# Experts in pairs on halves of the array with bias products on ScalarE, and rows of ones by transfer: two stages of an eight-core kernel

## The chip, the cores and the metric

One Trainium2 chip, all 8 cores, one launch. The metric is the device time in microseconds (us) of the slowest core. Each core computes 512 of the 4096 output rows, but repeats the first three layers for all rows, in an order of its own, so that the cores exchange nothing.

## What is computed

Four layers, each added to x (4096 x 128). `ln` is a layer norm without weights.

```python
x = x + _L0_gnn_ref(ln(x), ...)      # masked softmax over 4096 x 4096 adjacency, weights from f1[i] + f2[j]
x = x + _L0_ffn_ref(ln(x), ...)      # the layer that the change rebuilds
x = x + _L1_gnn_ref(ln(x), ...)      # masked attention, 2 heads of 64, 4096 x 4096
x = x + _L1_ffn_ref(ln(x), ...)      # causal attention of experts, then a small feed-forward

def _L0_ffn_ref(x, ...):             # B, A = 2048, 8 in the source; here 4096 rows
    shared = relu(relu(x @ sW1 + sb1) @ sW2 + sb2) @ sW3 + sb3          # 128 -> 128 -> 128 -> 128
    # four experts, e = 0..3: 128 -> 128 -> 64 -> 128
    all_out[e] = relu(relu(x @ eW1[e] + eb1[e]) @ eW2[e] + eb2[e]) @ eW3[e] + eb3[e]
    gates = softmax(x @ gW + gb)     # of the four, the two largest, softmax over these two
    return shared + sum_e coef[e] * all_out[e]                          # coef is 0 for two experts of a row
```

## The kernel before, in words

`build` calls the stages one after the other; each is a `Block` with one program per engine, and at its end all engines meet. Semaphores with wait_ge order everything within a block; an engine's instructions run in the order in which they are written. The 4096 rows are 32 tiles of 128 (NT), 8 chunks of 512 (NC). X, the running sum, stays in SBUF.

**`stage_moe` (L611 to L805)** is the feed-forward of layer 2. `stage_layernorm` runs first, with the stage's 14 weight transfers on SP (`load`, L657), and leaves the transposed rows YT. Then, in one block: GpSimd (POOL) sets H2 to ones (L681), since row 64 of H2 carries the experts' bias, and adds sb3 to all of X (L683). TensorE (PE) multiplies the 32 tiles by gW (L689). VectorE (DVE) works out the gates, the two largest and `coef` in some 40 small instructions (L765 to L786). Meanwhile PE, ScalarE (ACT) and DVE go through 8 chunks of 5 units (u = 0 is the shared network, 1 to 4 the experts): `first` (L701) one product 128x512 into a bank of p1; ACT's relu with bias to H1 (L742); `second` (L709) one product with 64 columns of weights (128 for u = 0) into p2; relu to H2 (L749); `third` (L716) four products, one per tile, of 65 rows (64 hidden and the row of ones, which meets eb3 in row 64 of W3) into p3; DVE adds coef times the result to X, tile by tile (L797, L799). p1, p2, p3, H1 and H2 have two buffers each. All of it is fp32. At the end of each chunk DVE takes its statistics for the next layer norm (L96).

**`stage_graph_attention` (L808 on)** splits q and k into fp16 high and low parts. Its first block (L891 to L965), after a layer norm, is called the projection block below: PE makes 32 units of 512 columns (L913), in turns of 8 of q and 8 of k for each head, in a ring of 4 buffers (`pe.wait_ge(los, n - PP + 1)`, L912); ACT writes the high part (L934, or L936 and L937 for k), DVE the low one (L948, L951), and after every second unit DVE turns one piece of the adjacency, 128x1024 int32 of 512 KB, into a bf16 mask (L857). SP reads the pieces ahead in four buffers (L849). POOL fills constants at the same time (L904): one16, the column of ones of V, then rows 64 to 95 of qB and of kB with zeros (8192 elements a row), rows 64 and 65 of kB with ones, and parts of We. The block ends with the values (L919, L940, L958) and their column sums (L925).

The second block does the attention for 8 chunks by an order of the work that `schedule` (L985) writes out. Each score product has three parts in one bank: kA with qA on 128 rows (L1229), kB with qB on 96 rows (L1231), of which 64 and 65 carry minus the row maximum (written by DVE in `row`, L1108) against the ones and 66 to 95 are zero, and the mask (L1234). The row maxima use two products on 64 rows, one in the upper and one in the lower half of the array (L1188, L1189).

## Time and profile before

| what | us |
|---|---|
| median of 3 runs (lowest, highest) | 1979.71 (1975.26, 1981.2) |
| the profiled execution's own time | 1981.3 |
| its span, slowest of 8 cores (fastest) | 1979.5 (1965.3) |
| PE, DVE, ACT, POOL busy | 1688.6, 1489.1, 1035.1, 1001.8 |

The profile is of core 0, the slowest. Its span is 1.8 us below the time of that execution. The stages follow one another, so the share of an engine over the whole span tells little: what counts is which engine the others wait for within a stage. On core 0 the stages are: graph layer 1 to 475.4 us, layer norm and gates to 505, the experts to 626.8, layer norm to 642, the projection block to 709.4, the attention to 1527, layer 4 to the end. In such a profile idle time is given with what ended it ("releaser"), and the granted TensorE clock as a share of 2.4 GHz: 1.00 or 0.50 are its two levels.

### The profile page before, as it was taken

Reading aid. Unit: us, or ns where it says so; the run is one execution under the profiler, and the core shown is the slowest. Engines: PE = TensorE matmul, PEld = TensorE weight load, DVE = VectorE, ACT = ScalarE, POOL = GpSimd, SP = SyncE. Lnnn points to the kernel's source line nnn. Section 1 sums busy time; section 2 is a strip of 40 time slices with the busy share of each in tenths; the row PEclk is TensorE's granted clock in tenths of the full one; section 3 lists DMA queues with packets and bytes.
Section 4 is the critical chain, followed back from the end, with each engine's and each line's share of the span. In section 5 each row is a group of like instructions: output and inputs, shape, how many; then the busy total and the mean of one; then the engine's idle time right before and its main releaser. Section 6 shows DMA issues by size and latency. Waiting matters only on the chain. (4 is left out here: it accounts for less than half of the span.)

```text
span 1979.5 us, 36537 instructions; the slowest of 8 cores (1965.3 to 1979.5 us)
## 1 busy us (share of the span) xinstructions
PE 1688.6 (85%) x13628; PEld 1060.5 (54%) x13628; DVE 1489.1 (75%) x2813; ACT 1035.1 (52%) x1791; POOL 1001.8 (51%) x813
## 2 busy tenths in 40 slices
PE   3688888888998757999999999999997779999992
PEld 3688888788555223444444444444454436666661
DVE  4688889985445877888888787878723688888875
ACT  0244444444344514766776767677775534444451
POOL 0388778875100403545555555555553436666670
PEclk9888889988898767999999999999999879999995
DMA  6455555530001502323232222323100310000000
GB/s 205 160 169 160 164 165 170 169 94 17 1 0 18 169 11 75 97 75 97 77 96 86 86 88 85 97 75 102 60 1 11 91 30 1 1 2 1 1 1 10
DMA packets 49475, 149.32 MB, mean 75 GB/s; under 512 B 10034, under 2 KB 13874, under 8 KB 49172
## 3 DMA queue, kind: packets, MB, share of 16 engines
q1 hardware_dynamic: 48724, 145.42, 24.3%
q8 instruction: 109, 1.79, 0.4%
q0 software_dynamic: 576, 1.57, 0.3%
q14 instruction: 66, 0.54, 0.1%
HBM read 141.60 MB, written 0.26 MB: 72 GB/s over the span
## 5 line engine op out<-in xcount | busy, mean ns | idle before, releaser
L1058 POOL TENSOR_TENSOR ga_probs_lo<-ga_probs,ga_probs_hi 128x512 f16<-128x512 f32 x336 | 399.5, 1202 | 450.6 <-ACT ga_probs_hi L1170 450.5
L1167 ACT ACTIVATE ga_probs<-ga_pt 128x512 f32<-128x512 f32 x512 | 306.8, 599 | 249.2 <-PE ga_pt L1234 246.6
L369 POOL TENSOR_TENSOR gat_logits<-gat_logits,gat_nm 128x512 f32<-128x512 f32 x240 | 323.1, 1380 | 113.8 <-DVE gat_logits L407 113.8
L1077 DVE CUSTOM_DVE_ANT_0 ga_junk<-ga_pm,ga_nm 128x1024 bf16<-128x1024 f32 x256 | 311.5, 1217 | 47.4 <-PE ga_pm L1189 41.3
L1170 ACT ACTIVATE ga_probs_hi<-ga_pt 128x512 f16<-128x512 f32 x512 | 306.3, 598 | 0.9 <-PE ga_poB L1260 0.9
L1528 POOL TENSOR_TENSOR sa_probs_lo<-sa_probs 128x1024 f16<-128x1024 f32 (+2 forms) x192 | 217.0, 1144 | 140.6 <-ACT sa_probs L1654 140.2
L510 PE MATMUL gat_po<-gat_V,gat_probs 128*128 128x129 f32 x2048 | 277.9, 292 | 0.4 <-ACT gat_probs L467 0.4
L467 ACT ACTIVATE gat_probs<-gat_logits,gat_f2s 128x512 f32<-128x512 f32 x256 | 182.5, 721 | 157.7 <-PE gat_po L510 78.8
L510 PEld LDWEIGHTS gat_po<-gat_V,gat_probs 128*128 128x128 f32 x2048 | 256.6, 203 | 3.0 <-ACT gat_probs L467 2.2
L1654 ACT ACTIVATE sa_probs<-sa_pt 128x1024 f32<-128x1024 f32 (+15 forms) x256 | 159.6, 624 | 177.9 <-PE sa_pt L1599 176.4
L1234 PEld LDWEIGHTS ga_pt<-identb,ga_nm 128*128 128x128 bf16 x2048 | 159.0, 98 | 123.5 <-issue 2.2
L1229 PE MATMUL ga_pt<-ga_qA,ga_kA 128*128 128x512 f16 x512 | 195.5, 382 | 17.2 <-ACT ga_probs_hi L1170 16.3
L407 DVE SCALAR_TENSOR_TENSOR gat_logits<-gat_pr,gat_f2s,gat_rows 128x512 f32<-128x512 f32 x256 | 180.5, 737 | 25.4 <-ACT gat_rows L459 23.6
L1234 PE MATMUL ga_pt<-identb,ga_nm 128*128 128x128 bf16 x2048 | 198.9, 219 | 0.0
L1231 PE MATMUL ga_pt<-ga_qB,ga_kB 96*128 96x512 f16 x512 | 196.0, 383 | 0.0
L1244 PE MATMUL ga_poA<-ga_probs_hi,ga_V 128*128 128x512 f16 x512 | 194.8, 381 | 0.7 <-ACT ga_probs_hi L1170 0.5
L1137 DVE TENSOR_TENSOR ga_probs_lo<-ga_probs,ga_probs_hi 128x512 f16<-128x512 f32 x176 | 137.4, 780 | 73.7 <-ACT ga_probs_hi L1170 73.4
L857 DVE TENSOR_SCALAR ga_nm<-ga_adj 128x1024 bf16<-128x1024 int32 x128 | 123.0, 961 | 40.9 <-DMA ga_adj<-in_adj 32.7
L564 DVE TENSOR_SCALAR gat_nm<-gat_adj 128x1024 bf16<-128x1024 int32 x128 | 135.2, 1059 | 13.2 <-DMA gat_adj<-in_adjT 13.1
L1257 PE MATMUL ga_poB<-ga_probs_lo,ga_V 128*32 128x512 f16 x1024 | 138.3, 384 | 3.4 <-DVE ga_probs_lo L1137 1.7
L1259 PE MATMUL ga_poB<-ga_probs_lo,ga_V 128*1 128x512 f16 x512 | 135.7, 379 | 0.0
L1260 PE MATMUL ga_poB<-ga_probs_hi,ga_V 128*1 128x512 f16 x512 | 135.7, 379 | 0.0
(313 smaller groups left out, 2970.2 us busy)
## 6 DMA issues: line engine op xcount, KB each, us to landing
gat_adj<-in_adjT SPq DMA_DIRECT2D x128, 512.0 KB, 5.0
ga_adj<-in_adj SPq DMA_DIRECT2D x128, 512.0 KB, 3.8
in2T<-in_inlayer2T SPq DMA_DIRECT2D x1, 2048.0 KB, 10.9
sa_KS<-sa_khi SPq DMA_DIRECT2D x16, 128.0 KB, 2.4
sa_QS<-sa_qhi POOLq DMA_DIRECT2D x8, 128.0 KB, 3.7
sa_KS<-sa_klo SPq DMA_DIRECT2D x8, 128.0 KB, 2.4
sa_causA<-in_causal_rows SPq DMA_DIRECT2D x1, 512.0 KB
sa_QS<-sa_qlo POOLq DMA_DIRECT2D x4, 128.0 KB, 4.1
```

What stands on the lines that cost most here:

```text
L369: pool.tensor_tensor(L[:, u % LS], L[:, u % LS], NM[:, c % 2, j], ALU.add).then_inc(masked_pool, 1)
L467: nc.scalar.activation(Pr[:, u % PSL], L[:, u % LS], ACT.Exp, bias=g.f2s[:, 0, j:j + 1]).then_inc(probs, 1)
L510: mm = nc.tensor.matmul(po[:, c % 2, t, 0:D + 1], Pr[:, u % PSL, t * P:(t + 1) * P], g.V[:, j, :], start=(j == 0 and t % 2 == 0), stop=Fal ...
L1058: pool.tensor_tensor(Pl[:, n % HSL], Pr[:, n % PSL], Ph[:, n % HSL], ALU.subtract).then_inc(lows_pool, 1)
L1077: dve.tensor_tensor_reduce(junk[:], pm[:, i % 2], NM[c % 2][:, q // 4, keys], 1.0, -2 * BIG, ALU.add, ALU.max, mx[:, h, q // 4, q % 4:q % ...
L1167: nc.scalar.activation(Pr[:, n % PSL], pt[:, n % 2], ACT.Exp).then_inc(probs, 1)
L1170: nc.scalar.activation(Ph[:, n % HSL], pt[:, n % 2], ACT.Exp).then_inc(highs, 1)
L1229: nc.tensor.matmul(pt[:, n % 2], kA[:, h, j * P:(j + 1) * P], qA[:, h, queries], start=True, stop=False, skip_group_check=True)
L1231: nc.tensor.matmul(pt[:, n % 2], kB[:, h, j * P:(j + 1) * P], qB[:, h, queries], start=False, stop=False, skip_group_check=True)
L1234: mm = nc.tensor.matmul(pt[:, n % 2, t * P:(t + 1) * P], NM[c % 2][:, t, j * P:(j + 1) * P], k.identb[:], start=False, stop=(t == CT - 1), ...
L1244: nc.tensor.matmul(poA[:], V[:, j, h, 0:2 * DH], Ph[:, n % HSL], start=(j == 0), stop=(j == NT - 1), skip_group_check=True)
L1528: eng.tensor_tensor(Pl[:, u % PSL, :, o:OWN], Pr[:, u % PSL, :, o:OWN], high(u, o), ALU.subtract).then_inc(done, 1)
```

## The change

Two stages are changed, and nothing else.

**Experts.** Two experts share the array. `second_pair` writes expert u into partitions 0 to 63 of p2 and its partner into 64 to 127 (column halves of the array); one relu of 128 rows serves both. `third_pair` reads rows 0 to 63 and 64 to 127 of H2 (row halves), tile by tile in turn, into two banks of p3. The bias eb3 leaves the products: ACT multiplies eb3, copied to all partitions, by coef for each tile and expert (`bias_share`), 16 products of 128x128 per chunk, one chunk ahead, and POOL adds them to X, 4 additions of 128x512 per chunk. H1 has five buffers, H2 three; p3 has four banks, whose last one holds the gates' products first. SP has 17 transfers instead of 14. DVE copies b2 together first; it takes the last statistics of two chunks at the end, since POOL serves chunk 0 last.

**Projection block.** kB and qB have 66 rows instead of 96. POOL no longer fills them: it fills one row pair of 512 ones, and SP, once that is done, copies it by two transfers over rows 64 and 65 of kB, ahead of its reads of the adjacency. Rows 66 to 95 don't exist any more, so nothing is filled there.

```diff
 def stage_moe(k, a, Y, YT):
+    PLACE = {1: 0, 2: 1, 3: 2, 4: 3, 0: 4}
+    PAIRS = ((1, 2), (3, 4))
+    BANKS = 4
+    BASE_ORDER = (*range(1, NC), 0)
...
+        H1 = k.sb(ctx, "moe_H1", [P, U, CW], F32)
+        H2 = k.sb(ctx, "moe_H2", [P, 3, CW], F32)
+        share = k.sb(ctx, "moe_share", [P, 2, N_EXP, CT, D], F32)
...
+        p3 = k.ps(ctx, "moe_p3", [P, BANKS, CT, P])
+        pg = p3[:, BANKS - 1, 0].rearrange("p (t e) -> p t e", e=N_EXP)
             def _(pool):
-                pool.memset(H2[:], 1.0).then_inc(ones_ok, 1)
                 pool.wait_ge(loaded, 16 * n_loads)
-                pool.tensor_tensor(k.X[:], k.X[:], b3[:].unsqueeze(1).broadcast_to([P, NT, D]), ALU.add).then_inc(based, 1)
+                pool.tensor_tensor(k.X[:], k.X[:], b3[:].unsqueeze(1).broadcast_to([P, NT, D]), ALU.add).then_inc(shared_b, 1)
+                pool.wait_ge(shared_b, 1)
+                for n, c in enumerate(BASE_ORDER):
+                    x = k.X[:, c * CT:(c + 1) * CT]
+                    if c == 0:
+                        pool.wait_ge(added, CT * U)
+                    for e in range(N_EXP):
+                        pool.wait_ge(parts, CT * (N_EXP * n + e + 1))
+                        pool.wait_ge(summed, N_EXP * n + e)
+                        pool.tensor_tensor(x, x, share[:, n % 2, e], ALU.add).then_inc(summed, 1)
             def _(pe):
+                def first(c, u):
+                    f = c * U + PLACE[u]
+                    if f >= 2:
+                        pe.wait_ge(r1, f - 1)
+                    nc.tensor.matmul(p1[:, f % 2], W1[:, u], YT[:, c * CW:(c + 1) * CW], start=True, stop=True).then_inc(h1, 1)
+                def second_pair(c, i):
+                    s = 3 * c + i
+                    pe.wait_ge(r1, c * U + PLACE[PAIRS[i][1]] + 1)
+                    if s >= 2:
+                        pe.wait_ge(r2, s - 1)
+                    for half, u in enumerate(PAIRS[i]):
+                        mm = nc.tensor.matmul(p2[half * E:(half + 1) * E, s % 2], W2[:, u - 1], H1[:, PLACE[u]], start=True, stop=True)
+                    mm.then_inc(h2, 1)
+                def second_shared(c):
+                    s = 3 * c + 2
+                    pe.wait_ge(r1, (c + 1) * U)
+                    pe.wait_ge(r2, s - 1)
+                    nc.tensor.matmul(p2[:, s % 2], W2s[:], H1[:, PLACE[0]], start=True, stop=True).then_inc(h2, 1)
+                def third_pair(c, i):
+                    b = c * U + 3 * i
+                    pe.wait_ge(r2, 3 * c + i + 1)
+                    if b + 1 >= BANKS:
+                        pe.wait_ge(added, CT * (b + 2 - BANKS))
+                    if c == 0 and i == 1:
+                        pe.wait_ge(read, 1)
+                    for t in range(CT):
+                        for half in range(2):
+                            rows = slice(half * E, (half + 1) * E)
+                            mm = nc.tensor.matmul(p3[:, (b + half) % BANKS, t], H2[rows, i, t * P:(t + 1) * P], W3[rows, i],
+                                                  start=(t == 0), stop=True, skip_group_check=True)
+                    mm.then_inc(h3, 1)
+                def third_shared(c):
+                    b = c * U + 2
+                    pe.wait_ge(r2, 3 * (c + 1))
+                    if b >= BANKS:
+                        pe.wait_ge(added, CT * (b + 1 - BANKS))
+                    for t in range(CT):
+                        mm = nc.tensor.matmul(p3[:, b % BANKS, t], H2[:, 2, t * P:(t + 1) * P], W3s[:], start=(t == 0), stop=True,
+                                              skip_group_check=True)
+                    mm.then_inc(h3, 1)
...
-                    first(0)
-                    for u in range(U):
-                        if u + 1 < U:
-                            first(u + 1)
-                        second(u)
-                        if u >= 1:
-                            third(u - 1)
-                    third(U - 1)
+                for c in range(NC):
+                    first(c, 1)
+                    first(c, 2)
+                    if c >= 1:
+                        third_shared(c - 1)
+                    first(c, 3)
+                    second_pair(c, 0)
+                    first(c, 4)
+                    if c >= 1:
+                        third_pair(c - 1, 1)
+                    first(c, 0)
+                    third_pair(c, 0)
+                    second_pair(c, 1)
+                    second_shared(c)
+                third_shared(NC - 1)
+                third_pair(NC - 1, 1)
             def _(act):
+                def relu1(c, u):
+                    act.wait_ge(h1, c * U + PLACE[u] + 1)
+                    if c >= 1:
+                        act.wait_ge(h2, 3 * (c - 1) + (3 if u == 0 else (u + 1) // 2))
+                    nc.scalar.activation(H1[:, PLACE[u]], p1[:, (c * U + PLACE[u]) % 2], ACT.Relu, bias=b1[:, u:u + 1]).then_inc(r1, 1)
+                def relu2(c, i):
+                    act.wait_ge(h2, 3 * c + i + 1)
+                    if c >= 1:
+                        act.wait_ge(h3, 3 * (c - 1) + (1, 3, 2)[i])
+                    nc.scalar.activation(H2[:, i], p2[:, (3 * c + i) % 2], ACT.Relu, bias=b2[:, i:i + 1]).then_inc(r2, 1)
+                def bias_share(n, e):
+                    if n >= 2:
+                        act.wait_ge(summed, N_EXP * (n - 2) + e + 1)
+                    for t in range(CT):
+                        j = BASE_ORDER[n] * CT + t
+                        nc.scalar.activation(share[:, n % 2, e, t], eb3[:, e], ACT.Copy, scale=coef[:, j, e:e + 1]).then_inc(parts, 1)
...
+                act.wait_ge(paired, 2)
+                for c in range(NC):
+                    relu1(c, 1)
+                    relu1(c, 2)
+                    if c >= 1:
+                        bias_share(c, 0)
+                    relu1(c, 3)
+                    relu2(c, 0)
+                    relu1(c, 4)
+                    if c == 0:
+                        act.wait_ge(w_in, 1)
+                        nc.scalar.activation(sm[:, 3], sm[:, 3], ACT.Exp).then_inc(w_out, 1)
+                    else:
+                        bias_share(c, 1)
+                    relu1(c, 0)
+                    if c >= 1:
+                        bias_share(c, 2)
+                    relu2(c, 1)
+                    relu2(c, 2)
+                    if c == 0:
+                        act.wait_ge(weighed, 1)
+                        for e in range(N_EXP):
+                            bias_share(0, e)
+                    else:
+                        bias_share(c, 3)
...
             def _(dve):
+                for c in range(NC):
+                    if c >= 1:
+                        dve.wait_ge(summed, N_EXP * (BASE_ORDER.index(c) + 1))
+                    add(c, 0, 1, 3 * c + 1)
+                    add(c, 1, 2, 3 * c + 1)
+                    add(c, 2, 0, 3 * c + 2)
+                    add(c, 3, 3, 3 * c + 3)
+                    add(c, 4, 4, 3 * c + 3)
+                    dve.wait_ge(added, CT * U * (c + 1))
+                    if c == NC - 1:
+                        dve.wait_ge(summed, N_EXP * NC)
+                        k.tile_stats(dve, range(CT))
+                    if c >= 1:
+                        k.tile_stats(dve, range(c * CT, (c + 1) * CT))
 def stage_graph_attention(k, a):
-    KB = DH + 32
+    KB = DH + 2
...
+            ones_row = k.sb(ctx, "ga_ones_row", [2, CW], F16)
             def _(sp):
+                    sp.wait_ge(filled, 3)
+                    for h in range(H):
+                        sp.dma_start(kB[DH:KB, h].rearrange("p (c n) -> p c n", n=CW),
+                                     ones_row[:].unsqueeze(1).broadcast_to([2, NC, CW])).then_inc(late, 16)
                     for n in range(QN):
                         read_adj(sp, n, n % AS, staged[n % AS])
-                    sp.wait_ge(late, 16 * 7)
+                    sp.wait_ge(late, 16 * (7 + H))
                 @block.gpsimd
                 def _(pool):
                     for n, (tile, value) in enumerate((
-                            (one16[:], 1.0), (V[:, :, :, 2 * DH:2 * DH + 1], 1.0), (qB[DH:KB], 0.0), (kB[DH:KB], 0.0),
-                            (kB[DH:DH + 2], 1.0), (We2[:, :, :, D:D + 1], 0.0), (We[0:DH, :, :, D:D + 1], 0.0),
+                            (one16[:], 1.0), (V[:, :, :, 2 * DH:2 * DH + 1], 1.0), (ones_row[:], 1.0),
+                            (We2[:, :, :, D:D + 1], 0.0), (We[0:DH, :, :, D:D + 1], 0.0),
                             (We[DH:BR], 0.0), (We[DH:DH + 1, :, :, D:D + 1], 1.0), (We[BR - 1:BR, :, :, D:D + 1], 1.0))):
                         pool.memset(tile, value).then_inc(filled, 1)
                         pool.wait_ge(filled, n + 1)
```

Names in the rows below: moe_p is p1, p2 or p3, moe_W is W1, W2 or W3.

TensorE, the experts' stage. Before, from the third product of `first` in a chunk to the third of `third`:

```order
-L701 MATMUL moe_p<-moe_YT,moe_W 128x512
-L709 MATMUL moe_p<-moe_H,moe_W 64x512
-L716 MATMUL moe_p<-moe_W,moe_H2s 128x128 x4
-L701 MATMUL moe_p<-moe_YT,moe_W 128x512
-L709 MATMUL moe_p<-moe_H,moe_W 64x512
-L716 MATMUL moe_p<-moe_W,moe_H 128x128 x4
```

In the changed kernel, one whole chunk from the third on:

```order
+L695 MATMUL moe_p<-moe_YT,moe_W 128x512 x2
+L736 MATMUL moe_p<-moe_W3s,moe_H 128x128 x4
+L695 MATMUL moe_p<-moe_YT,moe_W 128x512
+L704 MATMUL moe_p<-moe_H,moe_W 64x512 x2
+L695 MATMUL moe_p<-moe_YT,moe_W 128x512
+L725 MATMUL moe_p<-moe_W,moe_H 128x128 x8
+L695 MATMUL moe_p<-moe_YT,moe_W 128x512
+L725 MATMUL moe_p<-moe_W,moe_H 128x128 x8
+L704 MATMUL moe_p<-moe_H,moe_W 64x512 x2
+L712 MATMUL moe_p<-moe_H,moe_W2s 128x512
```

The five turns of first, second, third are now five of first, two pairs of second and one for the shared network, and the same of third, which for the second pair and the shared network runs a chunk later.

ScalarE, the same stage, the changed kernel, from the first relu of chunk 0 to the middle of chunk 1 (moe_small is the exponential in the gates, moe_share the product with eb3):

```order
+L770 ACTIVATE moe_H<-moe_p,moe_b 128x512 x3
+L777 ACTIVATE moe_H<-moe_p,moe_b 128x512
+L770 ACTIVATE moe_H<-moe_p,moe_b 128x512
+L801 ACTIVATE moe_small<-moe_small 128x32
+L770 ACTIVATE moe_H<-moe_p,moe_b 128x512
+L777 ACTIVATE moe_H<-moe_p,moe_b 128x512 x2
+L785 ACTIVATE moe_share<-moe_eb,moe_coef 128x128 x16
+L770 ACTIVATE moe_H<-moe_p,moe_b 128x512 x2
+L785 ACTIVATE moe_share<-moe_eb,moe_coef 128x128 x4
+L770 ACTIVATE moe_H<-moe_p,moe_b 128x512
+L777 ACTIVATE moe_H<-moe_p,moe_b 128x512
```

The 16 products stand in one piece after chunk 0, and in four pieces among the eight relus of each later chunk.

SyncE, the projection block, with the semaphores that it waits for:

```order
-L849 DMA ga_adj<-in_adj 128x1024 x4
-L849 DMA ga_adj<-in_adj 128x1024 [waits ga_converted] x12
...
+L967 DMA ga_kB<-ga_ones_row 2x8x512 [waits ga_filled]
+L967 DMA ga_kB<-ga_ones_row 2x8x512
+L919 DMA ga_adj<-in_adj 128x1024 x4
+L919 DMA ga_adj<-in_adj 128x1024 [waits ga_converted] x12
```

The reads of the adjacency now stand behind a wait for POOL's third fill and two small transfers.

## Rows read from the trace of the kernel before

**Rows 1.** Busy time by stretch of core 0, with the granted clock (PEclk).

```profile
core 0: us, PE busy (x) PEld busy (x) DVE busy (x) ACT busy (x) POOL busy (x), PEclk, DMA share, GB/s
518.00:626.80 108.80, 106.19 (x446) 53.62 (x446) 48.80 (x192) 49.30 (x72) 0.00 (x0) 1.00 0.00 1
...
642.00:693.50 51.50, 37.82 (x80) 14.73 (x80) 43.89 (x49) 29.12 (x50) 24.38 (x10) 0.80 0.51 163
```

**Rows 2.** Timeline, experts: start, us, engine, line, out<-in, count; first PE, then DVE.

```profile
505.03 3.75 PE L701 MATMUL moe_p<-moe_YT,moe_W 128*128 128x512 f32 x4 [1.17 <-ACTq L733]
...
609.43 1.88 PE L701 MATMUL moe_p<-moe_YT,moe_W 128*128 128x512 f32 x4
611.23 1.12 PE L709 MATMUL moe_p<-moe_H,moe_W 128*128 128x512 f32 x2
612.19 1.02 PE L701 MATMUL moe_p<-moe_YT,moe_W 128*128 128x512 f32 x2
613.14 1.07 PE L709 MATMUL moe_p<-moe_H,moe_W 128*64 128x512 f32 x2
614.15 1.16 PE L716 MATMUL moe_p<-moe_W,moe_H2s 128*128 128x128 f32 x8
...
517.08 1.13 DVE L799 SCALAR_TENSOR_TENSOR X<-moe_p,moe_cc,X 128x128 f32<-128x128 f32 x4 [0.16 <-DVE X L797]
...
524.46 0.15 DVE L790 TENSOR_SCALAR moe_cc<-moe_coef 128x16 f32<-128x16 f32 x1
...
612.07 0.16 DVE L790 TENSOR_SCALAR moe_cc<-moe_coef 128x16 f32<-128x16 f32 x1
...
625.88 0.87 DVE L96 BATCH_NORM_STATS2 ln_bn<-X 128x6 f32<-128x128 f32 x4
```

**Rows 3.** Timeline of PE in the attention, fp16 products on row halves.

```profile
800.29 0.39 PE L1188 MATMUL ga_pm<-ga_kB,ga_qA 64*128 64x512 f16 x1
800.29 0.39 PE L1189 MATMUL ga_pm<-ga_kA,ga_qA 64*128 64x512 f16 x1
800.52 0.38 PE L1188 MATMUL ga_pm<-ga_kB,ga_qA 64*128 64x512 f16 x1
```

**Rows 4.** Groups by line and shape, 505 to 627 us; last, over the span.

```profile
L742 ACT ACTIVATE moe_H<-moe_p,moe_b 128x512 f32<-128x512 f32 x40 | 27.5, 687 | 39.6 <-PE moe_p L701 39.6
...
L732 ACT ACTIVATE moe_G<-moe_G 128x128 f32<-128x128 f32 x1 | 0.3, 310 | 12.3 <-DVE moe_G L604 12.3
...
L683 POOL TENSOR_TENSOR X<-X,moe_b 128x4096 f32<-128x4096 f32 x1 | 8.9, 8862 | 0.0
```

**Rows 5.** Timeline of POOL, SP and DVE in the projection block.

```profile
642.72 6.92 POOL L904 MEMSET ga_qB<- 32x8192 f16 x1
649.70 14.77 POOL L904 MEMSET ga_kB<- 32x8192 f16 x2
...
642.11 1.76 SPq L849 DMA_DIRECT2D ga_adj<-in_adj  x4
...
646.70 3.49 DVE L857 TENSOR_SCALAR ga_nm<-ga_adj 128x1024 bf16<-128x1024 int32 x1 [1.17 <-DMA ga_adj<-in_adj]
...
651.30 6.30 DVE L857 TENSOR_SCALAR ga_nm<-ga_adj 128x1024 bf16<-128x1024 int32 x1
...
671.97 0.68 DVE L951 TENSOR_TENSOR ga_kA<-ga_pp,ga_kB 64x512 f16<-64x512 f32 x1
...
674.43 0.68 DVE L951 TENSOR_TENSOR ga_kA<-ga_pp,ga_kB 64x512 f16<-64x512 f32 x1
...
676.87 1.27 DVE L948 SCALAR_TENSOR_TENSOR ga_qB<-ga_pp,ga_qA 64x512 f16<-64x512 f32 x2
...
678.66 1.27 DVE L948 SCALAR_TENSOR_TENSOR ga_qB<-ga_pp,ga_qA 64x512 f16<-64x512 f32 x2
...
692.84 0.68 DVE L857 TENSOR_SCALAR ga_nm<-ga_adj 128x1024 bf16<-128x1024 int32 x1
```

**Rows 6.** PE alone, a stretch of the projection block: us, busy, granted clock, DMA.

```profile
648.00:650.00 2.00, 0.00 (x0) 0.91 0.82 330
```

More of the change, by code:

```diff
@@ L675, in stage_moe @@
         p2 = k.ps(ctx, "moe_p2", [P, 2, CW])
-        p3 = k.ps(ctx, "moe_p3", [P, 2, CT, P])
-        pg = k.ps(ctx, "moe_pg", [P, NT, N_EXP])
+        p3 = k.ps(ctx, "moe_p3", [P, BANKS, CT, P])
+        pg = p3[:, BANKS - 1, 0].rearrange("p (t e) -> p t e", e=N_EXP)
         with nc.Block() as block:
@@ new lines, in second_shared @@
+                def second_shared(c):
[11 more added lines that the diff above has]
+                    for t in range(CT):
+                        for half in range(2):
+                            rows = slice(half * E, (half + 1) * E)
+                            mm = nc.tensor.matmul(p3[:, (b + half) % BANKS, t], H2[rows, i, t * P:(t + 1) * P], W3[rows, i],
+                                                  start=(t == 0), stop=True, skip_group_check=True)
+                    mm.then_inc(h3, 1)
@@ L762, in _ @@
                 ch = Chain(dve, steps)
-                dve.sem_inc(added.sem, 2)
+                dve.wait_ge(loaded, 16 * n_loads)
+                for half in range(2):
+                    dve.tensor_copy(b2[half * E:(half + 1) * E, 0:2], b2e[half * E:(half + 1) * E, half::2]).then_inc(paired, 1)
                 dve.wait_ge(gated, 1)
-                ch.link(dve.tensor_tensor(G[:], pg[:], gb[:].unsqueeze(1).broadcast_to([P, NT, N_EXP]), ALU.add))
+                dve.tensor_tensor(G[:], pg, gb[:].unsqueeze(1).broadcast_to([P, NT, N_EXP]), ALU.add).then_inc(read, 1)
+                dve.wait_ge(read, 1)
                 emit_softmax4(dve, ch, G[:], sm[:, 0], exp_in, exp_out)
@@ new lines, in _, with add @@
+                dve.tensor_tensor(coef[:], sel[:, 0], sel[:, 1], ALU.add).then_inc(weighed, 1)
+                dve.wait_ge(weighed, 1)
+                dve.wait_ge(shared_b, 1)
+                def add(c, place, u, turns):
+                    b = c * U + place
+                    dve.wait_ge(h3, turns)
+                    dve.wait_ge(added, CT * b)
+                    for t in range(CT):
+                        x, o = k.X[:, c * CT + t], p3[:, b % BANKS, t]
+                        if u == 0:
+                            dve.tensor_tensor(x, o, x, ALU.add).then_inc(added, 1)
+                        else:
+                            dve.scalar_tensor_tensor(out=x, in0=o, scalar=coef[:, c * CT + t, u - 1:u], in1=x,
+                                                     op0=ALU.mult, op1=ALU.add).then_inc(added, 1)
```

117 lines of the change are left out of this document (24 added, 93 removed).

## The prediction

> **What bounds the kernel now.** I first read the busy time by stretch [rows 1]. In the experts' stretch, 518 to 626.8 us, TensorE is busy for 106.2 of 108.8 us at full clock, while VectorE and ScalarE are busy for less than half and POOL does nothing: TensorE sets this stage. In the projection block, 642 to 693.5 us, no engine is full and TensorE's clock is 0.80. Second, the timeline of the experts [rows 2]. VectorE copies its coefficients once per chunk, at 524.46 and six chunks later at 612.07: 87.6/6 = 14.60 us per chunk, or 0.97 us for each of the 15 units. A unit behind one of its own kind takes 0.90 us (two `first` between 609.43 and 611.23), one behind another kind 0.95 to 1.01 (611.23 to 612.19 to 613.14 to 614.15). A `second` with 64 columns of weights is no cheaper than one with 128: half of the array lies idle. Third, the timeline of the projection block [rows 5]. The first mask takes 3.49 us and the second 6.30, where a later one takes 0.68. The reader is to see that these two end when POOL's fills end: POOL fills qB from 642.72 to 649.64 and kB from 649.70 in two fills of some 7.4 us. VectorE's masks stand still while POOL fills, TensorE runs out of its four buffers and loses its clock: 0.91 with no product between 648 and 650 [rows 6], 0.50 after.
>
> **The experts, per chunk.** `first` stays five units, the shared network one `second` and one `third`. The pairs are the question: two pairs of `second`, two of `third`. That halves of the array can work at once, the fp16 products of the row maxima show [rows 3]: the upper and the lower half both start at 800.29, and the next pair 0.23 us later. No row shows it for fp32. An fp32 product is two records (x2 for one `first` [rows 2]), about 0.43 us each at 512 columns. If starts are in order, the second record of one half blocks the first record of the other until its own predecessor is through; then a pair of `second` is three records long, 0.97 + 0.43 = 1.40 us, and a pair of `third`, 16 records of 0.11 us (0.90/8), is 0.97 + 0.11 = 1.08. The bounds: 0.97 a pair if nothing is in the way, 1.94 if the halves don't overlap. I take the middle, since records overlap in fp16 and only the order within a half is added. A chunk is then 11 x 0.97 + 2 x 0.43 + 2 x 0.11 = 11.75 us instead of 14.60.
>
> **ScalarE** has eight relus of 0.687 us = 5.5 and 16 products. Nearest row: 0.310 us for an activation of the same 128x128 [rows 4]; 16 x 0.31 = 5.0, together 10.5 of 11.75 us, and the relus wait for TensorE anyway. Bounds for a product: 0.17 (a quarter of a relu, if cost goes by columns) and 0.69 (a whole relu, if it goes by instruction). **POOL**: its addition to all of X takes 8.86 us [rows 4], an eighth of it 1.1 us, four per chunk 4.4: hidden, a chunk ahead. **VectorE**: 20 additions at 0.28 (four in 1.13 [rows 2]) and four statistics at 0.22 are 6.5 us of 11.75, hidden too, until the end.
>
> **The sum of the stage.** Before, it runs from 505.03 to 626.75. (a) Chunk 0 starts at 503.9, since the first product no longer waits for ScalarE (1.17 us in its row [rows 2]). Nine units make 8 to 10 us: 9 x 0.97 + 0.86 + 0.11 = 9.7; the first two take 3.75 us instead of 1.80, as before at half clock, +1.95; some 0.7 for relus. TensorE is at chunk 1 at 516.3. (b) Chunk 1: 11.75 plus a wait that is new. `coef` is ready at about 515.8 (VectorE's second unit of additions is at 517.08 [rows 2]). ScalarE ends chunk 0's relus at 517.2, then does all 16 products, 5.0 us, then the relu that TensorE's third `first` needs: 522.9 instead of 519.2. Wait 3.7 us; 531.8. TensorE was idle for about 3 us before its clock fell in the projection block, so I add 2.0 for work at half clock, what the start cost. (c) Six chunks: 70.5; 604.3. (d) The end: two units of `third` and a relu's wait, 3.0; then eight additions, 2.3, and now eight statistics, 1.7, and 0.4 of waits, where before it was four and four (0.87 [rows 2]). 611.7. The stage gives 626.75 - 611.7 = 15.0 us. Three more transfers lie beside the layer norm ahead of it: nothing, or up to 1 us if they hold the block back. Row counts of 66 instead of 96 change nothing: the cost lies in the columns.
>
> **The projection block.** The two long fills go. POOL's third fill is now 512 elements, 0.46 us by the rate of qB's fill (6.92 us for 8192), and ends at about 643.2; SP then issues two transfers, 0.44 each (four in 1.76), so the first read of the adjacency goes out 2.1 us later. The first mask starts at 648.8 instead of 646.70, but takes 0.68. From there the later rows give the pace: with q, two units and a mask take 1.79 us (676.87 to 678.66), VectorE full; with k 2.46 (671.97 to 674.43). Seven pairs of q and eight of k: 12.5 + 19.7 = 32.2, last mask at 681.7, before 693.52 [rows 5]. Gain 11.8. Against it: TensorE is still idle for 2.5 us before 650 and may lose its clock once; 0 to 2.2 us, I take 0.8. The reads must come at 8.4 MB in 34 us, 247 GB/s, against 163 on average now [rows 1] and 330 in a good stretch [rows 6]: covered, not by much. The bounds are 6 and 13.5. I take 11.0. Nothing behind it moves.
>
> Sum: 15.0 + 11.0 = 26.0 us off the profiled execution's 1981.3, which is 1.6 above the median of the runs; off the median it gives **1953.7 us**.
>
> **The rivals.**
> *Full overlap.* Both halves run as if alone, a chunk is 11 x 0.97 = 10.7 us, and ScalarE's 10.5 is nearly the bound. 8 x 1.08 = 8.6 less: **1945**. For it: the fp16 rows; against: the two records. The Trainium skill's page "TensorE: Matmul & The Clock Gate" (Measured speedup vs the span model) says that packed products span one product and a few nanoseconds per tile; by that rule it would be this case.
> *No overlap in fp32.* A pair costs two units, a chunk 14.55 as before, and the stage has the new wait, its clock and the longer end on top: it ends about 5 us later than now; with the projection block's 11 that is **1974**. The only rows with overlap are fp16.
> *The projection block gives nothing*, because the reads come late or TensorE stays at half clock: **1965**. Rows 1 and 6 speak against it.
> *The halves hinder each other: slower.* In `third_pair` the halves alternate at each product: 20 changes per chunk, 160 in all. If each costs what a change of unit costs, 0.97 - 0.90 = 0.07 us, on top of no overlap: +11, **1985**. It decides from 0.04 us per change. Against it: rows 3 show alternating halves without a gap.
> *ScalarE becomes the bound.* From 0.39 us per product, (11.75 - 5.5)/16, a chunk grows; at 0.5 it is 13.5 us, **1968**; at 0.69 it is 16.5, **1992**. The row of 0.310 speaks against it. The page "TensorEngine Tiling (Array Packing)" (PSUM Bottleneck) of the Trainium skill warns that tiling speeds up TensorE but not the emptying of PSUM; here the relus of pairs fall from ten to eight per chunk, so by this rule alone nothing is lost.
>
> **How the numbers follow.** Chances: the forecast 0.50, full overlap 0.20, no overlap 0.11, nothing from the projection block 0.09, hindrance 0.05, ScalarE 0.05. The measurement can tell about 0.3%, 6 us, from no change: faster ends at 1973.8. The forecast, full overlap, the projection case, and half of no overlap and of ScalarE lie below: 0.88. Same 0.06, slower 0.06. The range takes in full overlap with no loss of clock (1941) and goes up to 1970, past the projection case and a ScalarE at 0.5 us; no overlap and hindrance are left out, 0.16 and the last bit of ScalarE.
>
> **What would show it.** In the changed profile: a chunk of experts every 11.75 us (10.7: full overlap; 14.5: none); the records of the two halves of `second` starting 0.43 us apart; a product of ScalarE at 0.31; TensorE idle 3.7 us near 520 behind ScalarE, with a clock of 0.5 after; the stage's last statistics at 611.7; every mask of the projection block at 0.68 us, the first one at 2.1 us more from the block's start, the last 39.5 us from it instead of 51.4. If the masks still take over 3 us, my reading of POOL's fills is wrong; if a pair takes 1.9 us, that of the halves.

## The result, and the profile after

| | before | changed |
|---|---|---|
| median, us (lowest, highest) | 1980.14 (1975.26, 1981.2) | 1960.4 (1950.13, 1988.36) |
| profiled execution's own time | 1981.3 | 1950.13 |
| its span, slowest core (fastest) | 1979.5 (1965.3) | 1948.3 (1929.4) |

The ratio is 0.9877, 95% interval 0.9849 to 0.9905. It leaves out the disturbed executions 1988.36 and 1962.84 of the four and so rests on two of the changed kernel. A second measurement (last experiment) gave 0.9832 (0.9817 to 0.9846): 33 us instead of 24. To judge the stages I therefore use marks within the profiles: the start of the experts' first product to the start of their last addition, and the start of the first unit of the projection block to the start of the last product for the column sums, on all 8 cores. Their means over the cores repeat to within 1 us in the two profiles of the changed kernel (98.3 and 98.5; 54.5 and 53.7), while single cores differ by up to 5 us in the second mark.

Core 2 is the slowest of the changed kernel. Busy time by stretch (us, PE, PEld, DVE, ACT, POOL, granted clock, DMA share, GB/s), to be read against [rows 1]:

```profile
516.00:532.00 16.00, 12.59 (x61) 5.52 (x60) 6.89 (x26) 13.32 (x36) 8.56 (x7) 0.89 0.00 0
532.00:599.00 67.00, 66.29 (x361) 31.82 (x359) 37.23 (x146) 59.09 (x146) 30.78 (x25) 1.00 0.00 1
621.30:640.00 18.70, 15.05 (x28) 6.21 (x28) 9.88 (x16) 8.77 (x15) 1.89 (x8) 0.82 0.70 226
```

TensorE still bounds the experts (66.29 of 67.00 us from 532 on), but ScalarE, under half busy before, now has 59.09 of 67 by its records: it is next. TensorE loses its time in two places, the start (clock 0.89) and the projection block's first part (0.82).

A chunk of experts on TensorE (start, length, engine, line; L695 is `first`, L704 a pair of `second`, L725 a pair of `third`, L712 and L736 the shared network's), to be read against [rows 2]:

```profile
543.08 1.88 PE L695 MATMUL moe_p<-moe_YT,moe_W 128*128 128x512 f32 x4
544.79 1.05 PE L736 MATMUL moe_p<-moe_W3s,moe_H 128*128 128x128 f32 x8
545.75 1.12 PE L695 MATMUL moe_p<-moe_YT,moe_W 128*128 128x512 f32 x2
546.81 1.08 PE L704 MATMUL moe_p<-moe_H,moe_W 128*64 128x512 f32 x4
547.82 1.12 PE L695 MATMUL moe_p<-moe_YT,moe_W 128*128 128x512 f32 x2
548.88 1.16 PE L725 MATMUL moe_p<-moe_W,moe_H 64*128 64x128 f32 x16
549.97 1.12 PE L695 MATMUL moe_p<-moe_YT,moe_W 128*128 128x512 f32 x2
551.02 1.16 PE L725 MATMUL moe_p<-moe_W,moe_H 64*128 64x128 f32 x16
552.12 1.08 PE L704 MATMUL moe_p<-moe_H,moe_W 128*64 128x512 f32 x4
553.12 1.12 PE L712 MATMUL moe_p<-moe_H,moe_W2s 128*128 128x512 f32 x2
554.09 1.88 PE L695 MATMUL moe_p<-moe_YT,moe_W 128*128 128x512 f32 x4
```

From `first` pair to `first` pair it is 554.09 - 543.08 = 11.01 us, before 14.60. A pair of `second`, four records, is followed after 1.01 us; a pair of `third`, sixteen records, after 1.09. So two units in fp32 on two halves cost the step of one: the halves overlap fully. The first records of both halves of `second` start within 0.02 us, where the prediction had expected 0.43 (busy time of that pair's records alone: stretch, its length, PE busy and the number of records begun, clock, DMA share, GB/s):

```profile
546.80:546.82 0.02, 0.01 (x2) 1.00 0.00 0
```

By the Trainium skill's page "TensorE: Matmul & The Clock Gate" (Measured speedup vs the span model) a packed group spans one product and some nanoseconds per tile; the trace agrees.

The start of the stage (the number in brackets is the engine's idle time and what ended it):

```profile
516.74 4.77 ACT L785 ACTIVATE moe_share<-moe_eb,moe_coef 128x128 f32<-128x128 f32 x16
521.41 1.25 ACT L770 ACTIVATE moe_H<-moe_p,moe_b 128x512 f32<-128x512 f32 x2
522.14 1.12 PE L695 MATMUL moe_p<-moe_YT,moe_W 128*128 128x512 f32 x2 [3.41 <-ACT moe_H L770]
524.83 2.07 PE L695 MATMUL moe_p<-moe_YT,moe_W 128*128 128x512 f32 x2
```

The sixteen bias products take 4.77 us in one piece, one every 0.29. TensorE waits 3.41 us for the relu behind them, and its `first` at 524.83 then takes 2.07 us instead of 1.12, half clock. Chunk 1 takes 16.1 us (515.96 to 532.07). The wait is 3.41 us on all eight cores, the loss of clock is not. On core 0 the `first` at 514.38, in the same place, takes 1.13 us, full clock, and chunk 1 takes 14.5:

```profile
512.31 1.13 PE L695 MATMUL moe_p<-moe_YT,moe_W 128*128 128x512 f32 x2 [3.41 <-ACT moe_H L770]
...
514.38 1.13 PE L695 MATMUL moe_p<-moe_YT,moe_W 128*128 128x512 f32 x2
```

Cores 2, 3 and 5 lose the clock there, the other five keep it; this is the difference between 99.3 and 97.7 us for the stage.

The projection block on core 2, to be read against [rows 5]:

```profile
621.31 5.39 PE L988 MATMUL ga_pp<-ga_YT,ga_Wq 128*128 128x512 f32 x12 [0.94 <-PEq L133]
621.87 0.52 POOL L979 MEMSET ga_ones_row<- 2x512 f16 x1
622.41 1.58 SPq L967 DMA_DIRECT2D ga_kB<-ga_ones_row  x2
624.03 7.81 SPq L919 DMA_DIRECT2D ga_adj<-in_adj  x6
629.00 0.69 DVE L927 TENSOR_SCALAR ga_nm<-ga_adj 128x1024 bf16<-128x1024 int32 x1 [4.32 <-DMA ga_adj<-in_adj]
...
662.90 0.67 DVE L927 TENSOR_SCALAR ga_nm<-ga_adj 128x1024 bf16<-128x1024 int32 x1
```

Every one of the block's 16 masks takes 0.67 to 0.69 us. But the reads go out only at 624.03, the first mask waits 4.32 us for its piece, and TensorE, out of its four buffers, idles 3.64 us. What follows depends on the core. TensorE's first work after that wait, on core 2 and then on core 6:

```profile
630.34 3.78 PE L988 MATMUL ga_pp<-ga_YT,ga_Wq 128*128 128x512 f32 x4 [3.64 <-DVE ga_qB L1023]
```

```profile
617.16 1.98 PE L988 MATMUL ga_pp<-ga_YT,ga_Wq 128*128 128x512 f32 x4 [2.86 <-DVE ga_qB L1023]
```

After 3.64 us of idling the two units take 3.78 us (half clock), after 2.86 us they take 1.98 (full). On cores 0, 3, 5 and 6 the wait is 2.33 to 2.86 us and the units take 1.98; on cores 1, 2, 4 and 7 it is 3.64 to 4.38 us and they take 2.52 to 3.78. The block takes 51.7 to 53.3 us to the sums on the former and 54.8 to 57.2 on the latter. The length of the wait alone doesn't decide it, though. TensorE in the same place in e7 (core 1) and in e4 (core 2), two of the experiments below:

```profile
617.32 3.59 PE L981 MATMUL ga_pp<-ga_YT,ga_Wq 128*128 128x512 f32 x4 [2.34 <-DVE ga_qB L1016]
```

```profile
634.72 1.98 PE L988 MATMUL ga_pp<-ga_YT,ga_Wq 128*128 128x512 f32 x4 [3.71 <-DVE ga_qB L1023]
```

After 2.34 us two units take 3.59 us (half clock), after 3.71 us they take 1.98 (full). What else decides it stays open.

**Where the time came from.** Mean of the 8 cores, us: experts 120.5 to 98.3 (-22.2); from the last addition to the first unit +0.5; to the column sums 66.5 to 54.5 (-12.0); from there to the attention's first score product 0.3 more, in the attention 1.5 less, behind it 0.4 more; the experts' first product comes 0.3 earlier. Spans -34.8. The attention takes 751 to 764 us by core and execution, whichever kernel it is in; the experts' first product comes at 491 to 505 us. These two spreads decide which core ends last; I take them to be why the slowest core's time moves by 24 to 33 us where the stages move by 34, but no run shows it by itself.

### The profile page after: what moved, and what is told of

Read it like the earlier page. It is cut to its first block and busy times, and to the rows that moved or that the text cites. A ratio compares the mean times of both kernels' runs of the same rounds, so it can differ in the third digit from the quotient of the medians.

```text
span 1948.3 us, 36636 instructions; the slowest of 8 cores (1929.4 to 1948.3 us)
## 1 busy us (share of the span) xinstructions
PE 1660.6 (85%) x13628; PEld 1046.4 (54%) x13628; DVE 1473.0 (76%) x2807; ACT 1058.5 (54%) x1903; POOL 1020.1 (52%) x842
## 5 line engine op out<-in xcount | busy, mean ns | idle before, releaser
L1304 PE MATMUL ga_pt<-ga_qA,ga_kA 128*128 128x512 f16 x512 | 195.2, 381 | 17.5 <-ACT ga_probs_hi L1245 16.5
L1306 PE MATMUL ga_pt<-ga_qB,ga_kB 66*128 66x512 f16 x512 | 195.8, 382 | 0.0
L1212 DVE TENSOR_TENSOR ga_probs_lo<-ga_probs,ga_probs_hi 128x512 f16<-128x512 f32 x176 | 131.1, 745 | 70.3 <-ACT ga_probs_hi L1245 70.0
L927 DVE TENSOR_SCALAR ga_nm<-ga_adj 128x1024 bf16<-128x1024 int32 x128 | 105.9, 827 | 54.4 <-DMA ga_adj<-in_adj 41.6
## 6 DMA issues: line engine op xcount, KB each, us to landing
in2T<-in_inlayer2T SPq DMA_DIRECT2D x1, 2048.0 KB, 11.9
```

The lines of the kernel that those rows point to most:

```text
L1304: nc.tensor.matmul(pt[:, n % 2], kA[:, h, j * P:(j + 1) * P], qA[:, h, queries], start=True, stop=False, skip_group_check=True)
L1306: nc.tensor.matmul(pt[:, n % 2], kB[:, h, j * P:(j + 1) * P], qB[:, h, queries], start=False, stop=False, skip_group_check=True)
```

## The experiments

All stretches below are ranges over the 8 cores, worked out from each kernel's profile by the two marks above.

| kernel | ratio to before (95%) | experts, us | first unit to sums, us | mean of 8 spans |
|---|---|---|---|---|
| before | | 119.7-121.2 | 65.1-67.6 | 1971.9 |
| changed | 0.9877 (0.9849-0.9905) | 97.6-99.3 | 51.7-57.2 | 1937.1 |
| e1 experts alone | 0.9893 (0.9856-0.993) | 97.6-99.3 | 65.4-67.6 | 1948.0 |
| e2 projection alone | 0.9938 (0.9909-0.9968) | 119.6-121.2 | 51.3-56.2 | 1957.2 |
| e3 whole array | 0.9921 (0.9893-0.9948) | 117.0-117.4 | 52.4-57.0 | 1956.7 |
| e4 half by half | 0.9883 (0.9864-0.9901) | 107.3-108.0 | 51.5-57.9 | 1948.2 |
| e5 POOL fills back | 1956.08 us, one run | 97.6-99.3 | 66.3-70.0 | 1948.1 |
| e6 early reads | 1944.38 us, profiled run | 97.7-99.3 | 48.4-50.5 | 1931.9 |
| e7 spread products | 1942.03 us, one run | 96.2-96.4 | 53.8-56.9 | 1936.1 |
| e9 pairs together | 1946.57 us, one run | 96.3-98.0 | 51.4-57.3 | 1935.5 |
| e10 all three | 0.9765 (0.975-0.9779) | 91.5-92.0 | 48.5-49.5 | 1924.3 |
| e11 changed, again | 0.9832 (0.9817-0.9846) | 97.6-99.3 | 51.4-57.3 | 1935.8 |

**The two halves of the change, alone (e1, e2).** e1 is the kernel before with the new `stage_moe`, e2 the kernel before with the new `stage_graph_attention`.

> The kernel before with only the experts' stage rebuilt. My theory: the halves of the array overlap fully in fp32, so the experts' stretch (first product to last addition) falls from 119.7-121.2 us to 97.6-99.3 on every core, about 22 us, and nothing of it depends on the projection block, which keeps its masks of 3.5 and 6.3 us. Time about 1980 - 22 = 1958, ratio 0.989. Rival: part of the gain of either stage is given back behind it (clock of the attention); then this kernel comes out at 1965 or more although its stretch is 22 us shorter, and the attention stretch (before 753-761 us per core) is longer by the same amount.

> The kernel before with only the projection block changed (66 rows, ones by transfer). Theory: first unit to column sums falls from 65.3-67.9 us to 52-57.5, 8 to 14 us by core; time about 1980 - 11 = 1969, ratio 0.9945, and this and the kernel with the other half of the change add up to the whole. Rival (nothing from the projection block): 1980, the shorter masks are paid for by late reads.

Both stretches came as in the whole change, and neither stage changed the other. e1's median was 1960.37, e2's 1968.63. The ratios leave 1.1% and 0.6%, together 1.7%, as the second measurement of the whole has it; the first had 1.2%. e1's rival is not borne out: its attention takes 755 to 762 us.

**No halves (e3).**

```diff
-    mm = nc.tensor.matmul(p2[half * E:(half + 1) * E, s % 2], W2[:, u - 1], H1[:, PLACE[u]], start=True, stop=True)
+    mm = nc.tensor.matmul(p2[:, s % 2], W2[:, 2 * i:2 * i + 2].rearrange("p e n -> p (e n)"), H1[:, PLACE[u]], start=True, stop=True)
...
-    rows = slice(half * E, (half + 1) * E)
+    rows = slice(0, P)
```

> The changed kernel with its pairs on the whole array: each product of a pair of second writes all 128 columns (the weights of both experts side by side), each of third reads all 128 rows. It computes other values than the reference; counts, columns, order and waits are those of the changed kernel. Theory (the gain is the overlap of the halves): a pair takes two units again, 1.8 to 1.95 us instead of 1.08 and 1.16, a chunk 11.0 + 2 x 0.85 + 2 x 0.8 = 14.3 us instead of 11.01, the stage ends some 25 us later, 1960 + 25 = 1985, no gain left from the stage. Rival (the gain comes from five banks and buffers and fewer relus, not from overlap): a chunk stays near 11-12 us.

TensorE's timeline on core 2:

```profile
560.05 1.88 PE L704 MATMUL moe_p<-moe_H,moe_W 128*128 128x512 f32 x4
561.77 1.02 PE L695 MATMUL moe_p<-moe_YT,moe_W 128*128 128x512 f32 x2
562.63 1.95 PE L725 MATMUL moe_p<-moe_W,moe_H 128*128 128x128 f32 x16
564.41 1.02 PE L695 MATMUL moe_p<-moe_YT,moe_W 128*128 128x512 f32 x2
```

A pair costs two units, 1.72 and 1.78 us. So without the halves there is no overlap, and the stage takes 117.2 us instead of 98.3. My number missed, though: from one `first` pair at 543.20 to the next at 556.42 it is 13.2 us, not 14.3. A unit among others on the whole array is followed after 0.86 us, where one beside a pair on halves takes 0.97 to 1.06. That surcharge belongs to the changes between the whole array and its halves (e9), of which this kernel has none.

So the 18.9 us between e3 and the changed kernel are not the overlap alone. Per chunk, four units less at 0.86 to 0.89 us are worth 3.5 us, and the changes take about 1.3 back: 13.2 to 11.0. The kernel before seems to pay such changes as well, around its four `second` with 64 columns, each of which is followed after 1.00 to 1.01 us; it has the same 15 units as e3 and takes 14.6 us for them. No run takes that apart from its order and buffers. Of its 3.6 us more than the changed kernel's chunk, eight times 28.7 us, the stage keeps 22.2. By my estimate 3.4 go to the new wait and 0.6 to the clock (1.6 us on three of eight cores), and some 2.5 to the two ends of the stage, which were not taken apart.

**The order within a pair (e4).**

```diff
-    for t in range(CT):
-        for half in range(2):
+    for half in range(2):
+        for t in range(CT):
```

> The changed kernel with third_pair writing the four products of the upper half first, then the four of the lower half, instead of in turn. Theory (products start in order, and one on the other half starts beside a running one): only the last record of the first half has a partner beside it, a pair of third takes 1.16 + 0.8 = about 1.9 us, a chunk 11.0 + 1.6 = 12.6, the stage 12 us longer, 1972. Rival (the halves have queues of their own and run ahead of each other): a pair stays at 1.16, a chunk at 11.0, time 1960.

```profile
547.84 1.71 PE L725 MATMUL moe_p<-moe_W,moe_H 64*128 64x128 f32 x16
549.48 1.12 PE L695 MATMUL moe_p<-moe_YT,moe_W 128*128 128x512 f32 x2
```

The same sixteen records are followed after 1.64 us instead of 1.09, and the stage is 9.4 us longer (107.7 against 98.3; sixteen pairs at 0.55 are 8.8). So the order matters, and the rival's 1.16 us falls. But the theory's 1.9 us was too much as well, and the records say why. Those of `third_pair` begun by 548.39 and by 548.40 (columns as for the pair of `second` above):

```profile
547.80:548.39 0.59, 0.55 (x5) 1.00 0.00 0
547.80:548.40 0.60, 0.56 (x6) 1.00 0.00 0
```

Records of one half start 0.11 us apart, so the sixth, within 0.01 us of the fifth, must be the lower half's first, although three of the upper half's eight stand ahead of it. A half does run ahead of the other, but here by three records and no more; thirteen steps of 0.11 and about 0.20 for the changes (e9) make the 1.64. In the time of the whole kernel (1958.95) the 9 us don't show against the first measurement (0.9883 and 0.9877) and do show against the second (0.9832): a warning for reading single ratios here.

**POOL's fills back, without the rows (e5).**

```diff
     (one16[:], 1.0), (V[:, :, :, 2 * DH:2 * DH + 1], 1.0), (ones_row[:], 1.0),
+    (V[:], 1.0), (V[:], 1.0), (V[:], 1.0),
...
+    act.wait_ge(filled, 6)
```

> The changed kernel, in which POOL, after the row of ones, fills V three times more with ones (8256 fp16 elements a row each, as long as the former fills of qB and kB); ScalarE waits for these before it writes V. Theory (a long fill of POOL makes VectorE's mask stand still): three fills of about 7 us; the masks that meet them take 3 to 7 us instead of 0.68, and first unit to column sums goes from 51.7-57.2 us back to 64-70, the time up by about 10 us, although rows 66 to 95 and the products on 96 rows stay away. Rival (the gain came from 66 rows or from shorter waits for the fills' results): masks stay at 0.68 and the block at 52 to 57 us.

POOL, then VectorE, on core 2:

```profile
608.85 21.90 POOL L980 MEMSET ga_V<- 128x8256 f16 x3
614.41 1.97 DVE L927 TENSOR_SCALAR ga_nm<-ga_adj 128x1024 bf16<-128x1024 int32 x1 [3.32 <-DMA ga_adj<-in_adj]
616.30 1.26 DVE L1025 SCALAR_TENSOR_TENSOR ga_qB<-ga_pp,ga_qA 64x512 f16<-64x512 f32 x2
617.49 6.35 DVE L927 TENSOR_SCALAR ga_nm<-ga_adj 128x1024 bf16<-128x1024 int32 x1
...
624.95 6.35 DVE L927 TENSOR_SCALAR ga_nm<-ga_adj 128x1024 bf16<-128x1024 int32 x1
```

A fill takes 7.3 us (21.90/3), so the three end at 616.2, 623.5 and 630.8. Each mask that meets one ends just behind it (616.4, 623.8, 631.3), the low parts of q between them run at their usual pace, two in 1.26 us, and the block is back at 66.3 to 70.0 us (before: 65.1 to 67.6). So POOL's fills were the cost, and that the rows are gone gives nothing else that shows. The Trainium skill's page "SBUF — State Buffer" (🔬 SBUF: two separate sides) calls the ports that VectorE and GpSimd share an exclusive lock for a whole instruction; the trace agrees for the masks.

**Reads ahead of the block (e6).**

The first lines stand at the end of `load`, behind the weights.

```diff
+                for n in range(AS):
+                    read_adj(sp, n, n, staged[n])
...
-                    for n in range(QN):
+                    for n in range(AS, QN):
```

> The changed kernel with the first four reads of the adjacency issued by SP behind the weight transfers of the layer norm, ahead of the projection block, into the same buffers. Theory (the block now waits 4.3 us for its first piece, since the transfers of ones and POOL's fill lie ahead of the reads): the first mask starts 2 to 3 us after the first unit instead of 6.3 to 8.4, TensorE doesn't idle 3.6 us and keeps its clock, first unit to column sums 47 to 50 us instead of 51.7-57.2. Rival (the reads are bandwidth bound in the block): the first mask is early, but a later one waits longer, and the sums come at 52 or later.

```profile
609.22 3.24 PE L990 MATMUL ga_pp<-ga_YT,ga_Wq 128*128 128x512 f32 x7 [0.94 <-PEq L133]
612.52 0.67 DVE L927 TENSOR_SCALAR ga_nm<-ga_adj 128x1024 bf16<-128x1024 int32 x1
```

The first mask starts 3.3 us after the first unit instead of 7.7, TensorE's clock stays 1.00, and the block takes 48.4 to 50.5 us, at the upper end of what was expected. On all eight cores the first mask starts at 3.3 us and no wait of the kind above is left. The mean gain is 5.3 us (54.5 to 49.2). It holds more than the delay that the transfers of ones added: the kernel before issued its reads inside the block, too.

**Bias products spread (e7).** ScalarE's program becomes the eight relus with `products(count)` behind each, from a list of all 128: 6 behind chunk 0, then 2, 2, 2, 2, 2, 2, 3, 3 per chunk.

> The changed kernel with ScalarE's 128 bias products spread: 6 behind chunk 0, then 18 per chunk, two or three behind each relu, instead of 16 in one piece behind chunk 0 and four at a time. Theory (the piece of 16 holds TensorE up for 3.4 us and costs its clock): the wait for the relu in chunk 1 falls under 0.5 us, chunk 1 takes 11.0 to 11.8 us instead of 16.5, first product to last addition 97.6-99.3 becomes 92.5-95. Rival (ScalarE, 8 relus and 18 products, 10.8 of 11.0 us, becomes the bound): later chunks take 11.3 us or more, and the stretch stays within 1 us of 98.

```profile
512.53 1.13 PE L695 MATMUL moe_p<-moe_YT,moe_W 128*128 128x512 f32 x2 [0.49 <-ACT moe_H L770]
...
520.96 1.88 PE L695 MATMUL moe_p<-moe_YT,moe_W 128*128 128x512 f32 x4
...
532.18 1.88 PE L695 MATMUL moe_p<-moe_YT,moe_W 128*128 128x512 f32 x4
```

Half right. The wait in chunk 1 fell to 0.49 us and half clock is gone, but each later chunk takes 11.22 us instead of 11.01: two products behind every relu stand ahead of relus that TensorE waits for. The stretch gains 2 us on average, less than the 4 to 5 expected.

**Pairs together (e9).**

```diff
     first(c, 3)
+    first(c, 4)
     second_pair(c, 0)
-    first(c, 4)
     if c >= 1:
         third_pair(c - 1, 1)
...
```

ScalarE's `relu1(c, 4)` moves ahead of `relu2(c, 0)` in the same way.

> The changed kernel with the fourth first ahead of the first pair of second, so that this pair stands directly ahead of a pair of third: per chunk two changes fewer between the whole array and its halves. In the run on the whole array a unit took 0.86 us where the changed kernel's take 0.96 to 1.01. Theory (each change of the tile shape costs about 0.05 to 0.1 us): a chunk takes 10.8 to 10.9 us instead of 11.01, the stretch 97 us instead of 98. Rival (the longer units are a matter of waits or of the order of banks): chunk 11.0 or more.

```profile
540.57 1.98 PE L695 MATMUL moe_p<-moe_YT,moe_W 128*128 128x512 f32 x4
542.49 1.08 PE L704 MATMUL moe_p<-moe_H,moe_W 128*64 128x512 f32 x4
543.50 1.16 PE L725 MATMUL moe_p<-moe_W,moe_H 64*128 64x128 f32 x16
...
551.38 1.98 PE L695 MATMUL moe_p<-moe_YT,moe_W 128*128 128x512 f32 x4
```

551.38 - 540.57 = 10.81 us, 0.20 less for the same work. Take the whole array, its column halves (`second_pair`) and its row halves (`third_pair`) as three modes. A chunk of the changed kernel changes its mode seven times, this one six times: so one change costs 0.20 us. The steps show it as well. A unit on the whole array among others is followed after 0.86 us, the one at 553.12 in the changed kernel, which comes from a pair and goes to a `first`, after 0.97, and a `first` between two pairs after 1.06: about half of the price falls on the unit ahead of the change and half on the one behind it. It is also paid between the two kinds of halves: the pair of `second` ahead of a pair of `third` is followed after 1.01 us, as one ahead of a `first`. By the Trainium skill's page "TensorEngine Tiling (Array Packing)" (Key Properties) a change of the tiling mode drains TensorE, and a change of the tile alone doesn't; a price of this kind the trace bears out, as the sixteen records of a pair of `third` change their half at every step and take 1.09 us.

**All three, and the changed kernel beside it (e10, e11).** e10 has the edits of e6 and e9 and the products as 5 behind chunk 0, then 1, 3, 2, 1, 4, 5, 1, 1.

> The changed kernel with the three edits that the looks spoke for: the first four reads of the adjacency ahead of the block, the pairs together, and the bias products spread (5 behind chunk 0, then 18 per chunk, now as 1, 3, 2, 1, 4, 5, 1, 1 behind the eight relus, few ahead of a relu that TensorE waits for). Theory: the parts add up. Chunk 10.8 us with no wait in chunk 1, first product to last addition 91.5 to 93 us instead of 97.6-99.3; first unit to sums 48.5-50.5 instead of 51.7-57.2; together 10 to 12 us below the changed kernel, about 1947 as the median, ratio 0.983 to the kernel before. Rival 1 (ScalarE's order still holds TensorE up, as in the run that spread them evenly, 11.22 us per chunk): stretch 94.5 to 96, ratio 0.985. Rival 2 (the slowest core is set by the attention and the first layer, which vary by 10 us, so that shorter stages don't show in the time): both stretches shorter, ratio within 0.002 of the changed kernel's.

> The changed kernel once more, beside the version above on the same chip, for a ratio with a narrower interval. Theory: 0.9877 again, within 0.002; experts' stretch 97.6 or 99.3 us by core, first unit to sums 51.5 to 57.5.

```profile
522.87 1.88 PE L695 MATMUL moe_p<-moe_YT,moe_W 128*128 128x512 f32 x4
524.59 1.05 PE L736 MATMUL moe_p<-moe_W3s,moe_H 128*128 128x128 f32 x8
525.48 1.88 PE L695 MATMUL moe_p<-moe_YT,moe_W 128*128 128x512 f32 x4
527.29 1.08 PE L704 MATMUL moe_p<-moe_H,moe_W 128*64 128x512 f32 x4
...
533.51 1.88 PE L695 MATMUL moe_p<-moe_YT,moe_W 128*128 128x512 f32 x4
```

A chunk takes 10.64 us (533.51 - 522.87), experts 91.5 to 92.0, the block 48.5 to 49.5. That a chunk is 0.17 us shorter still than in e9 lies in the two steps ahead of the first pair: the shared network's `third` is followed after 0.89 us instead of 0.96, and the two `first` behind it take 1.81 instead of 1.92. In e9 that `first` starts right behind a relu of ScalarE that it waits for, in e10 the relu is done earlier. e10's median is 1931.75 us (ratio 0.9765), e11's 1945.37 (0.9832), side by side on one chip: e10 beats both kernels, the changed one by 0.7%, 13.6 us. The parts add up, and rivals 1 and 2 fall; the ratio of 0.983 that I expected was reckoned from 0.9877 and missed with it. e11 contradicts my expectation of 0.9877 within 0.002, although its stretches are those of the first measurement: the 0.0045 lie in the comparison of whole executions, not in a stage. Why the two measurements differ by more than their intervals was not found (the first rests on two executions of the changed kernel, the second on five); the attention's spread by core, above, is the only thing seen to move by so much.

## Why the prediction was right and where it was wrong

- **Total.** 1953.7 was forecast, 26.0 us off. The first measurement gave 24 us, the second 33, the marks 34. The time lies within the range, but that 24 comes so near to 26 is luck: by the marks the sum was too small by some 8 us, nearly all of it in one term.
- **TensorE bounds the experts; the pairs are the question.** Right. The step that failed is the cost of a pair, "I take the middle": 1.40 us for `second`, 1.08 for `third`. A pair of `second` measured 1.01, and a chunk 11.01 instead of 11.75. The rival of full overlap had the mechanism. The argument was that with starts in order the second record of one half blocks the first of the other. But both halves' first records start within 0.02 us, and in e4 the lower half starts three records ahead of its turn. The 1.08 for `third` against 1.09 is luck: its records take 0.90 (eight steps of 0.11), and the rest is the change of mode.
- **The step of a unit.** 0.97 us was taken for all eleven, with 0.07 in it for "a change of unit". What costs is the change of mode, 0.20 us (e9), on top of 0.86 to 0.89; with seven of them a chunk takes 11.01, not the rival's 10.7. "No overlap" and "the halves hinder each other" fall: a pair of `third` with its changes of half takes 1.09 us.
- **ScalarE's product.** 0.31 forecast; the records have 0.39, but one follows the other after 0.29. ScalarE is not the bound, but close: e7's 11.22 shows the price of a bad order.
- **The new wait.** 3.7 us forecast, 3.41 measured on every core, at the place and behind the piece named. The loss of clock after it, taken at 2.0 us, is 1.6 on three cores and nothing on five.
- **By terms, core 2** (504.1 to 605.4): chunk 0 11.9 (forecast 12.4), chunk 1 16.1 (17.5), six chunks 66.1 (70.5), end 7.3 (7.4); 101.3 instead of 107.8. Before it was 121.7 on core 0.
- **POOL's additions**: 1.27 us each instead of 1.1, hidden.
- **Projection block.** The cause was right (e5), and all masks take 0.68. Two sizes were off: the two transfers of ones take 0.79 us each to issue, not 0.44, and the first mask comes at 7.7 us from the block's start (629.00 - 621.3) where 6.7 was forecast (648.8 against 642.1); the loss of clock, taken at 0.8 us, is nothing on four cores, and the blocks of the other four are 1.5 to 5.5 us longer. On core 2, the worst, the last mask ends 42.3 us from the start of the block (from 621.3 to the end of the one at 662.90) instead of 39.5 (39.6 by its own terms); over the cores it is 38.4 to 42.3, on average 40.3, which is the forecast with its 0.8 us for the clock, although its parts were off. And three masks stood behind fills before, not two: the third took 6.3 us as well. Mean gain to the sums 12.0 against 11.0.
- **66 rows instead of 96** give nothing by themselves: the product's record takes 0.38 us with either, and the attention takes 757.7 us on average in e2 (66 rows) and 757.6 in e1 (96).

## What to carry to other kernels

Two 64-wide units on halves of the array cost the time of one also in fp32, if their products alternate half by half in the queue; then keep units of one mode together, since each change between the whole array, column halves and row halves cost 0.20 us here. The kernel before seems to have paid this as well, with single 64-column products among whole ones. When work moves to an engine that was idle, ask where its piece stands in that engine's order: sixteen cheap products in a row cost TensorE 3.4 us, and three of eight cores their clock as well. And small transfers put ahead of large reads on one queue delay all of them (here by about 2 us): issue the reads first, before the block if the buffers are free.

## What was not expected of the hardware

VectorE's first instructions of the changed stage copy 64x2 values. Both together take 9.02 us, from 491.56 to 500.58, while POOL adds sb3 to X from 491.55 to 500.37. VectorE, then POOL, on core 2:

```profile
491.56 9.02 DVE L821 COPY moe_b<-moe_b2e 64x2 f32<-64x2 f32 x2 [4.17 <-PEq L133]
491.55 8.82 POOL L677 TENSOR_TENSOR X<-X,moe_b 128x4096 f32<-128x4096 f32 x1 [22.17 <-SPq L673]
```

That POOL's addition holds them up is inferred from these times; no run leaves it out. It costs nothing here, as the gates' products run meanwhile, but warns that a VectorE instruction's length needn't come from its size while POOL works. Another is the price of a change of mode (e9), which shows as no wait. The last is how little the length of a wait says of the clock: after the same 3.41 us three cores lost it and five kept it, and in the projection block it was lost in one case after 2.34 us and kept in another after 3.71.
